# Transposing and normalising a group's weighed sums in two halves, as two entries of the ring of banks, in an attention and mixture-of-experts kernel

## The chip, the cores and the metric

The kernel runs on one core of a Trainium2 chip. The metric is the device time of one execution in microseconds (us). Engines are named as in the profile: PE is TensorE, DVE VectorE, ACT ScalarE, POOL GpSimd, and SP issues most DMAs.

## The reference, cut to what matters

Four sequences of 512 tokens with 128 features go through one block: a modulated layer norm, attention with 16 heads of 8 features, an output projection, a second norm, and a mixture of 8 experts of which each token takes two.

```
h = layernorm(x) * (1 + ca) + sa
k, q, v = h @ Wk, h @ Wq, h @ Wk            # 16 heads of 8 features
attn = softmax((q * scale) @ (k * scale).T) # 512 x 512 for each sequence and head
x = x + ga * ((attn @ v) @ Wo + bo)
h = layernorm(x) * (1 + cb) + sb
x = x + gb * ffn(h)                         # top 2 of 8 experts, exact GELU, 128 -> 512 -> 128
```

## The kernel before, in words

Attention is worked in 16 groups (`GROUPS`): a sequence and four of its heads each. A group has 8 units (`UNITS`, the loop over `s`). In a unit TensorE computes two blocks of scores (L1321, keys by queries, kind "sc"), the score maxima of one query tile of the group two ahead (L1310, into `mxp`, two buffers), and two halves of a key tile's weighed sum (L1337, into `pv`), three units behind the scores. ScalarE takes the exponential of every block of scores (L837). VectorE reduces the maxima of every unit (L989, `max_unit`); a buffer of `mxp` is free when its reduction is done, so maxima u wait for reduction u - 2.

`vcur` holds the values with a column of ones behind, so a weighed sum of a head carries its denominator. When a group's sums are complete, ScalarE copies them from `pv` to `o_sb` (L790, in unit 2 of the next group, and TensorE begins the next sums only then). In unit 4 TensorE turns `o_sb` in four transposes of 128 x 128 (`turn_out`, L1351) into one bank, and VectorE normalises it (`normalise`): a reciprocal of the 16 denominators of each partition (L996) and a product (L998) into `attn`. When a sequence's four groups are in `attn`, `turn_attn` (L1358) transposes them in unit 6 of the next group, and `out_proj` (L1366) follows.

The order of the work is written out by hand: every engine runs through the same loop over groups and units and calls what `extras(G, s)` lists. All of these results go through three PSUM banks, `ring_ps`, handed out in turn: `ring` lists all entries in the order in which TensorE writes them, and `take(kind, n)` lets TensorE write entry p only when entry p - 3 is emptied, which is told by a semaphore of the engine that reads it (`emptied`; for "o" it is `attn_r`, raised by `normalise`). Engines execute in order: what stands behind a waiting instruction waits too. Behind the last group come `turn_out`, the first transpose of the experts' rows (kind "xb", L1433) and the projection of the last sequence.

VectorE has more to do in some groups: `add_y` and `stats_2` (groups 4 and 5, and the like of the later sequences), `choose` and `place`, which pick and number the experts (group 6, and again in 10 and 14). Groups 14 and 15 have no maxima, since none are two groups ahead.

Of the kernel before, what the change touches and what calls it, by code (L numbers as in the profile page):

```python
# [37 lines left out]
P = 128  # L38
HEADS = 16
HG = 4  # L40
# [7 lines left out]
def build(nc, x, cT, wk, wqp, wkp, wo, bo, router_wT, w1b, w2T, b2, wmod, out):  # L48
    B, T, E = x.shape
    S = E // HEADS  # L50
    TT = T // P
    NT = B * TT
    GB = HEADS // HG
# [16 lines left out]
    GROUPS = B * GB  # L70
# [27 lines left out]
    with ExitStack() as ctx:  # L98
# [18 lines left out]
        attn = sb("attn", [P, NT, E])  # L117
# [21 lines left out]
        ident = sb("ident", [P, P])  # L139
# [30 lines left out]
        o_sb = sb("o_sb", [P, T])  # L170
        rden = sb("rden", [P, TT, HG])
# [53 lines left out]
        xb = [v_room[:, ROW * r:ROW * (r + 1)] for r in range(XR)]  # L225
# [78 lines left out]
        def extras(G, s):  # L304

            b, g = G // GB, G % GB
            todo = []
            if s == 3 and 0 <= G + 1 < GROUPS:
                todo.append(("m", G + 1))
            if s == 4 and G >= 1:  # L310
                todo.append(("o", G - 1))
            if (G, s) in AHEAD:
                todo.append(AHEAD[(G, s)])
            if b >= 1 and (g, s) in BEHIND:
                todo.append((BEHIND[(g, s)], b - 1))
            return todo
# [4 lines left out]
        ring = [("xnT", 0)]  # L321
        for G in range(-2, GROUPS):
            for s in range(UNITS):
                if G >= 0:
                    ring += [("sc", NS * G + 2 * s), ("sc", NS * G + 2 * s + 1)]
                ring += extras(G, s)
        ring += [("o", GROUPS - 1), ("xb", 0)]
        for i in range(BLOCKS):
            for side in range(2):
                if (i, side) in LAST:  # L330
# [9 lines left out]
        def tiles(kind, n):  # L340

            return bank(kind, n)[:].rearrange("p (t e) -> p t e", e=P)
# [412 lines left out]
        def _(act):  # L755
# [30 lines left out]
            def o_copy(G):  # L786
                act.wait_ge(pv_done, 2 * TT * (G + 1))
                if G >= 1:
                    act.wait_ge(oT_ps, G)
                act.copy(o_sb[:], pv[:]).then_inc(o_r, 1)  # L790

            def a_copy(d):
# [46 lines left out]
            for G in range(-2, GROUPS):  # L839
                b, g = G // GB, G % GB  # L840
# [63 lines left out]
        def _(dve):  # L904
# [83 lines left out]
                    dve.wait_ge(mneg_r, G - 1)  # L988
                dve.tensor_reduce(mcol[G % 2][:, :, u], mxp[u % 2][:], AX_X, ALU.max, negate=True).then_inc(mx_used, 1)  # L989

            def normalise(G):
                b, g = G // GB, G % GB
                dve.wait_ge(oT_ps, G + 1)
                o = tiles("o", G).rearrange("p q (h c) -> p q h c", c=32)
                rd = rden[:].rearrange("p q (h o) -> p q h o", o=1)
                link(dve.reciprocal(rd, o[:, :, :, S:S + 1]))  # L996
                dst = attn[:, b * TT:(b + 1) * TT, HG * S * g:HG * S * (g + 1)].rearrange("p q (h s) -> p q h s", s=S)
                dve.tensor_tensor(dst, o[:, :, :, 0:S], rd.broadcast_to((P, TT, HG, S)), ALU.mult).then_inc(attn_r, 1)  # L998

            def add_y(d):  # L1000

# [133 lines left out]
            for G in range(-2, GROUPS):  # L1135
                b, g = G // GB, G % GB
# [68 lines left out]
            expert = load_experts(dve, mybir.EngineType.DVE, 0, 0, FULL)  # L1205
            pick_w1(0)
            pick_w1(1)
            normalise(GROUPS - 1)
            keep_dest(0)
            for i in range(BLOCKS + 1):  # L1210
                last_batch(i, 0)
# [29 lines left out]
        def _(pe):  # L1241
# [5 lines left out]
            def take(kind, n):  # L1247

                place = place_of[(kind, n)]
                if place >= len(ring_ps):  # L1250
                    was, m = ring[place - len(ring_ps)]
                    pe.wait_ge(emptied[was], m if was in "qk" else m + 1)
# [94 lines left out]
            def turn_out(G):  # L1347
                take("o", G)
                pe.wait_ge(o_r, G + 1)
                for t in range(TT):  # L1350
                    last = pe.transpose(tiles("o", G)[:, t, :], o_sb[:, P * t:P * (t + 1)], ident[:])  # L1351
                last.then_inc(oT_ps, 1)

            def turn_attn(d):
                take("aT", d)
                pe.wait_ge(attn_r, GB * (d + 1))
# [71 lines left out]
            turn_out(GROUPS - 1)  # L1428

            def turn_block(i):  # L1430
                pe.wait_ge(xb_in[i % XR], 16 * (i // XR + 1))
# [83 lines left out]
```

## Time and profile before

| | |
|---|---|
| median of 3 runs | 324.81 us (324.49 to 327.86) |
| profiled execution | 326.64 us, span 324.2 us, mean granted clock 0.956 |
| PE, matmuls | 279.8 us busy, 86% |
| DVE | 247.6 us, 76% |
| ACT | 225.4 us, 70% |
| POOL | 181.2 us, 56% |
| DMA queues | 31.10 MB, 96 GB/s on average |

The span runs from the first to the last instruction; the profiled execution's own time lies 2.4 us over it. Attention fills the stretch from about 49 to 230 us, the experts what follows. A share of busy time is an average over stages with different limits; what a small move costs is read from the order in time of the engines in one group. In a row of the order in time, merged instructions show their number behind x, and the brackets tell how long the engine stood idle before them and what released it. Matmuls overlap, so their durations are longer than the distance of their starts.

### The profile page before, as it was taken

The page shows a single profiled execution, that of the slowest core. Times are in us where ns is not written, and L with a number is a line of the kernel's source. Part 1 is how long each engine was busy: PE and PEld are TensorE (multiplying, and loading weights), DVE is VectorE, ACT ScalarE, POOL GpSimd, SP SyncE. Part 2 cuts the span into 40 slices and gives each one's busy share as a digit, 9 for nine tenths or more (in the row PEclk, how much of TensorE's full clock was granted, in tenths as well). Part 3 has the DMA queues.
Part 4 walks back from the last instruction along what each step waited for, and adds up shares of the span by engine and source line. Part 5 has one row for each costly group of instructions (what it writes and reads, how often), then busy time and mean ns, then how long its engine had stood idle before and what let it go on. Part 6 is the DMA issues. An engine that isn't in the chain of part 4 may idle for free.

```text
span 324.2 us, 7635 instructions
## 1 busy us (share of the span) xinstructions
PE 279.8 (86%) x2507; PEld 150.8 (47%) x2507; DVE 247.6 (76%) x536; ACT 225.4 (70%) x534; POOL 181.2 (56%) x277
## 2 busy tenths in 40 slices
PE   1837999899998988998988998998799999999920
PEld 1532442223223332233332232333599999999920
DVE  5547699899998989989889989753277856554694
ACT  1330349999998768987779987799565766677661
POOL 6362188949767625785425605365044777765560
PEclk9995799999999999999899999999999999999985
DMA  6111434421043213336414520334411524310606
GB/s 186 41 48 41 155 95 150 133 74 48 18 136 109 68 54 85 95 94 193 128 45 140 150 68 0 103 115 149 107 35 35 132 83 137 96 59 19 217 3 194
DMA packets 31958, 31.10 MB, mean 96 GB/s; under 512 B 5567, under 2 KB 24835, under 8 KB 31920
## 3 DMA queue, kind: packets, MB, share of 16 engines
q1 hardware_dynamic: 29088, 26.04, 28.0%
q0 software_dynamic: 2400, 4.28, 4.1%
q8 instruction: 20, 0.33, 0.4%
q10 hardware_dynamic: 432, 0.30, 0.4%
q14 instruction: 18, 0.15, 0.1%
HBM read 16.69 MB, written 12.60 MB: 90 GB/s over the span
## 4 chain that ended last, share of the span: by engine, by line
PE 61%; DVE 13%; ACT 7%; POOL 5%; issue 4%; DMA 4%; ACTq 4%; SPq 1%; DVEq 0%; POOLq 0%
PE pv L1337 15%; PE mxp L1454 9%; PE mxp L1442 9%; PE ring L1321 8%; PE mxp L1310 6%; DVE mcol L989 5%; ACTq L351 4%; ACT probs L837 3%; PE ring L1351 3%; PE ring L1270 3%; ACT o_sb L790 2%; PE ring L1366 1%; PE ring L1381 1%; PE mxp L1270 1%; PE ring L1433 1%
## 5 line engine op out<-in xcount | busy, mean ns | idle before, releaser
L989 DVE TENSOR_REDUCE mcol<-mxp 128x2 f32<-128x1024 f32 x128 | 149.2, 1220 | 16.7 <-PE mxp L1310 16.0
L837 ACT ACTIVATE probs<-ring 128x512 f32<-128x512 f32 x256 | 138.9, 600 | 21.6 <-PE ring L1321 19.0
L1337 PE MATMUL pv<-probs,vcur 128*32 128x256 f32 x1024 | 82.2, 394 | 5.0 <-ACT o_sb L790 4.2
L1310 PE MATMUL mxp<-ks,qs 48*128 48x512 bf16 x256 | 73.3, 397 | 10.6 <-DMA ks<-parts_k 5.4
L1321 PE MATMUL ring<-qs,ks 51*128 51x512 bf16 x256 | 78.2, 385 | 1.2 <-DVE attn L998 0.9
L682 POOL DMA_INDIRECT y_scr<-probs,dest x39 | 41.1, 1054 | 24.3 <-DVE dest L1152 15.0
L1337 PEld LDWEIGHTS pv<-probs,vcur 128*32 128x32 f32 x1024 | 20.9, 108 | 55.2 <-issue 36.3
L862 ACT ACTIVATE g_sb<-mxp,w_blk 128x128 f32<-128x128 f32 x156 | 44.7, 376 | 2.2 <-PE mxp L1442 2.1
L675 POOL DMA_INDIRECT slots_scr<-h2c,pos x32 | 31.8, 995 | 17.8 <-DVE pos L1055 7.8
L1442 PE MATMUL mxp<-xbT,w_blk 128*128 128x128 f32 x312 | 41.4, 276 | 0.4 <-ACT xbT L870 0.4
L1442 PEld LDWEIGHTS mxp<-xbT,w_blk 128*128 128x128 f32 x312 | 38.0, 192 | 0.6 <-ACT xbT L870 0.6
L1321 PEld LDWEIGHTS ring<-qs,ks 51*128 51x128 bf16 x256 | 17.0, 94 | 41.9 <-ACT probs L837 24.3
L870 ACT COPY xbT<-ring 128x128 f32<-128x128 f32 x39 | 10.4, 266 | 24.1 <-PE ring L1433 23.9
L1168 DVE TENSOR_TENSOR probs<-mxp,b_row 128x128 f32<-128x128 f32 x39 | 11.4, 292 | 20.1 <-PE mxp L1454 18.9
L1162 DVE COPY w_blk<-w_all 128x1028 f32 (+1 forms) x39 | 22.8, 587 | 1.9 <-issue 1.5
L1454 PE MATMUL mxp<-w_blk,g_sb 128*128 128x128 f32 x176 | 23.4, 276 | 0.3 <-ACT g_sb L862 0.3
L605 POOL CAST mneg<-mcol 128x16 bf16<-128x16 f32 x16 | 3.1, 196 | 36.3 <-DVE mcol L989 35.8
L1310 PEld LDWEIGHTS mxp<-ks,qs 48*128 48x128 bf16 x256 | 13.5, 94 | 21.0 <-DVE mcol L989 11.5
L1454 PEld LDWEIGHTS mxp<-w_blk,g_sb 128*128 128x128 f32 x176 | 21.4, 192 | 0.5 <-ACT g_sb L862 0.5
L574 POOL COPY vcur<-v_all 128x128 f32<-128x128 f32 x16 | 4.6, 289 | 24.8 <-PE pv L1337 24.8
L1454 PE MATMUL mxp<-w_all,g_sb 128*128 x136 | 18.1, 276 | 0.0
L1454 PEld LDWEIGHTS mxp<-w_all,g_sb 128*128 128x128 f32 x136 | 16.6, 192 | 0.1
(202 smaller groups left out, 330.9 us busy)
## 6 DMA issues: line engine op xcount, KB each, us to landing
q_scr<-parts_q SPq DMA_DIRECT2D x24, 128.0 KB
k_scr<-parts_k SPq DMA_DIRECT2D x24, 128.0 KB
ks<-k_scr SPq DMA_DIRECT2D x28, 96.0 KB, 2.2
qs<-q_scr SPq DMA_DIRECT2D x28, 96.0 KB, 2.3
v_all<-slots_scr SPq DMA_DIRECT2D x39, 64.5 KB, 1.9
w_all<-in_w1b SPq DMA_DIRECT2D x8, 258.0 KB
w_all<-in_w2T SPq DMA_DIRECT2D x8, 256.0 KB
probs<-y_scr SPq DMA_DIRECT2D x8, 256.0 KB, 3.5
```

The costliest lines, as they stand in the source:

```text
L351: engine.dma_start(to[row:row + S], parts[n][at:at + S * PAIRS, part[slot], :]).then_inc(done, 16)
L675: pool.indirect_dma_start(slots_scr, bass.IndirectOffsetOnAxis(ap=pos[d % 2][:, k:k + 1], axis=0), h2c[:, n, t, :], None).then_inc(ent_w[d ...
L682: pool.indirect_dma_start(y_scr, bass.IndirectOffsetOnAxis(ap=dest[:, i:i + 1], axis=0), yb[i % XR], None, bounds_check=2 * TOK - 1, oob_i ...
L837: act.activation(probs[:, kt, j, :], bank("sc", NS * G + n)[:], ACT.Exp, scale=EXP_SCALE).then_inc(p_ready, 1)
L862: last = act.activation(g_sb[i % 2][:, P * f:P * (f + 1)], hp[i % 2][:, P * f:P * (f + 1)], ACT.Gelu, bias=w_blk[i % WR][:, FF + f:FF + f ...
L989: dve.tensor_reduce(mcol[G % 2][:, :, u], mxp[u % 2][:], AX_X, ALU.max, negate=True).then_inc(mx_used, 1)
L1162: dve.tensor_copy(w_blk[i % WR][:, 0:n], w_all[:, bass.ds(expert[i] * WX, n)]).then_inc(w1_r, 1)
L1310: last = pe.matmul(mxp[u % 2][:, a, :], qs[g][rows, pr, P * qt:P * (qt + 1)], ks[g][rows, pr, :], start=True, stop=True)
L1321: pe.matmul(bank("sc", NS * G + n)[:], ks[g][rows, pr, P * kt:P * (kt + 1)], qs[g][rows, pr, :], start=True, stop=True).then_inc(sc_ready, 1)
L1337: last = pe.matmul(pv[32 * j:32 * (j + 1), cols], vcur[G % 2][:, kt, j, :], probs[:, kt, j, cols], start=kt == 0 and c == 0, stop=kt == TT ...
L1442: last = pe.matmul(hp[i % 2][:, P * f:P * (f + 1)], w_blk[i % WR][:, P * f:P * (f + 1)], xbT[i % 2][:], start=True, stop=True)
L1454: last = pe.matmul(y, g_sb[i % 2][:, P * f:P * (f + 1)], w2, start=f == 0, stop=f == FC - 1)
```

## The change

`extras` now lists two entries for the sums of a group, the first in unit 4 and the second in unit 5; each covers two of the four tiles of 128 queries. `turn_out(n)` transposes two tiles into a bank of its own, and `normalise(n)` takes the reciprocal of 8 denominators and multiplies 64 elements of each partition. The ring has one more entry per group, and `oT_ps` and `attn_r` count halves. Behind the last group both halves follow each other.

```
--- before.py
+++ after.py
@@ -307,8 +307,8 @@
             todo = []
             if s == 3 and 0 <= G + 1 < GROUPS:
                 todo.append(("m", G + 1))
-            if s == 4 and G >= 1:
-                todo.append(("o", G - 1))
+            if s in (4, 5) and G >= 1:
+                todo.append(("o", 2 * (G - 1) + s - 4))
             if (G, s) in AHEAD:
                 todo.append(AHEAD[(G, s)])
             if b >= 1 and (g, s) in BEHIND:
@@ -324,7 +324,7 @@
                 if G >= 0:
                     ring += [("sc", NS * G + 2 * s), ("sc", NS * G + 2 * s + 1)]
                 ring += extras(G, s)
-        ring += [("o", GROUPS - 1), ("xb", 0)]
+        ring += [("o", 2 * GROUPS - 2), ("o", 2 * GROUPS - 1), ("xb", 0)]
         for i in range(BLOCKS):
             for side in range(2):
                 if (i, side) in LAST:
@@ -786,7 +786,7 @@
             def o_copy(G):
                 act.wait_ge(pv_done, 2 * TT * (G + 1))
                 if G >= 1:
-                    act.wait_ge(oT_ps, G)
+                    act.wait_ge(oT_ps, 2 * G)
                 act.copy(o_sb[:], pv[:]).then_inc(o_r, 1)
 
             def a_copy(d):
@@ -988,14 +988,18 @@
                     dve.wait_ge(mneg_r, G - 1)
                 dve.tensor_reduce(mcol[G % 2][:, :, u], mxp[u % 2][:], AX_X, ALU.max, negate=True).then_inc(mx_used, 1)
 
-            def normalise(G):
+            def normalise(n):
+
+
+                G, m = n // 2, TT // 2
                 b, g = G // GB, G % GB
-                dve.wait_ge(oT_ps, G + 1)
-                o = tiles("o", G).rearrange("p q (h c) -> p q h c", c=32)
-                rd = rden[:].rearrange("p q (h o) -> p q h o", o=1)
+                rows = slice(b * TT + m * (n % 2), b * TT + m * (n % 2 + 1))
+                dve.wait_ge(oT_ps, n + 1)
+                o = tiles("o", n)[:, 0:m].rearrange("p q (h c) -> p q h c", c=32)
+                rd = rden[:, m * (n % 2):m * (n % 2 + 1)].rearrange("p q (h o) -> p q h o", o=1)
                 link(dve.reciprocal(rd, o[:, :, :, S:S + 1]))
-                dst = attn[:, b * TT:(b + 1) * TT, HG * S * g:HG * S * (g + 1)].rearrange("p q (h s) -> p q h s", s=S)
-                dve.tensor_tensor(dst, o[:, :, :, 0:S], rd.broadcast_to((P, TT, HG, S)), ALU.mult).then_inc(attn_r, 1)
+                dst = attn[:, rows, HG * S * g:HG * S * (g + 1)].rearrange("p q (h s) -> p q h s", s=S)
+                dve.tensor_tensor(dst, o[:, :, :, 0:S], rd.broadcast_to((P, m, HG, S)), ALU.mult).then_inc(attn_r, 1)
 
             def add_y(d):
 
@@ -1205,7 +1209,8 @@
             expert = load_experts(dve, mybir.EngineType.DVE, 0, 0, FULL)
             pick_w1(0)
             pick_w1(1)
-            normalise(GROUPS - 1)
+            for n in (2 * GROUPS - 2, 2 * GROUPS - 1):
+                normalise(n)
             keep_dest(0)
             for i in range(BLOCKS + 1):
                 last_batch(i, 0)
@@ -1344,16 +1349,18 @@
                 pe.transpose(bank("m", G)[:].bitcast(BF16)[0:PARTS * NS, 0:P], mneg[G % 2][:].rearrange("p a i n -> p (a i n)"),
                              identb[:]).then_inc(mT_ps, 1)
 
-            def turn_out(G):
-                take("o", G)
+            def turn_out(n):
+                G, m = n // 2, TT // 2
+                take("o", n)
                 pe.wait_ge(o_r, G + 1)
-                for t in range(TT):
-                    last = pe.transpose(tiles("o", G)[:, t, :], o_sb[:, P * t:P * (t + 1)], ident[:])
+                for t in range(m):
+                    at = P * (m * (n % 2) + t)
+                    last = pe.transpose(tiles("o", n)[:, t, :], o_sb[:, at:at + P], ident[:])
                 last.then_inc(oT_ps, 1)
 
             def turn_attn(d):
                 take("aT", d)
-                pe.wait_ge(attn_r, GB * (d + 1))
+                pe.wait_ge(attn_r, 2 * GB * (d + 1))
                 for t in range(TT):
                     last = pe.transpose(tiles("aT", d)[:, t, :], attn[:, d * TT + t, :], ident[:])
                 last.then_inc(aT_ps, 1)
@@ -1425,7 +1432,8 @@
             expert = load_experts(pe, mybir.EngineType.PE, 0, 0, FULL)
             for n in range(UNITS * GROUPS - WEIGH_AT, 2 * TT * GROUPS):
                 weigh(n)
-            turn_out(GROUPS - 1)
+            for n in (2 * GROUPS - 2, 2 * GROUPS - 1):
+                turn_out(n)
 
             def turn_block(i):
                 pe.wait_ge(xb_in[i % XR], 16 * (i // XR + 1))
```

TensorE, units 4, 5 and 6 of group 2, before (L1321 scores, L1310 maxima, L1337 weighed sums, L1351 the transposes; the semaphores that a row waits for stand in brackets, `mrow_r` and `p_ready` being ScalarE's, `mx_used` and `attn_r` VectorE's):

```order
L1351 MATMUL ring<-ident,o_sb 128x128 [waits o_r,mrow_r]
L1351 MATMUL ring<-ident,o_sb 128x128 x3
L1321 MATMUL ring<-qs,ks 128x512 [waits p_ready]
L1310 MATMUL mxp<-ks,qs 128x512 [waits mx_used]
L1310 MATMUL mxp<-ks,qs 128x512
L1321 MATMUL ring<-qs,ks 128x512 [waits p_ready]
L1337 MATMUL pv<-probs,vcur 32x256 [waits p_ready]
L1337 MATMUL pv<-probs,vcur 32x256 x3
L1321 MATMUL ring<-qs,ks 128x512 [waits attn_r]
```

The same place now (the lines are L1326, L1315, L1342 and L1358):

```order
L1358 MATMUL ring<-ident,o_sb 128x128 [waits o_r,mrow_r]
L1358 MATMUL ring<-ident,o_sb 128x128
L1326 MATMUL ring<-qs,ks 128x512 [waits p_ready]
L1315 MATMUL mxp<-ks,qs 128x512 [waits mx_used]
L1315 MATMUL mxp<-ks,qs 128x512
L1326 MATMUL ring<-qs,ks 128x512 [waits p_ready]
L1342 MATMUL pv<-probs,vcur 32x256 [waits p_ready]
L1342 MATMUL pv<-probs,vcur 32x256 x3
L1358 MATMUL ring<-ident,o_sb 128x128 [waits o_r,attn_r]
L1358 MATMUL ring<-ident,o_sb 128x128
L1326 MATMUL ring<-qs,ks 128x512 [waits p_ready]
```

Two transposes stay where the four were; the other two stand ahead of the scores of unit 6, and the wait for `attn_r`, which those scores had, is now the second pair's. The next wait for `attn_r` is that of the first score of unit 7.

VectorE in group 6, before: the reductions L989, `place` (L1046 to L1055), and the normalising (L996, L998) with the reduction that follows:

```order
L989 TENSOR_REDUCE mcol<-mxp 128x2 [waits mx_ready] x2
L1046 TENSOR_TENSOR run<-ring,run 128x8 [waits px_ps]
L1047 TENSOR_TENSOR slots<-ring,run 128x32 [waits dchain]
L1050 TENSOR_TENSOR hslots<-hot,slots 128x64 [waits dchain]
L1052 TENSOR_REDUCE posf<-hslots 128x8 [waits dchain]
L1055 CAST pos<-posf 128x8 [waits dchain]
L989 TENSOR_REDUCE mcol<-mxp 128x2 [waits mx_ready] x2
L996 RECIPROCAL rden<-ring 128x16 [waits oT_ps]
L998 TENSOR_TENSOR attn<-ring,rden 128x4x32 [waits dchain]
L989 TENSOR_REDUCE mcol<-mxp 128x2 [waits mx_ready] x3
```

The same place now (`place` is L1050 to L1059, the normalising L1000 and L1002):

```order
L1059 CAST pos<-posf 128x8 [waits dchain]
L989 TENSOR_REDUCE mcol<-mxp 128x2 [waits mx_ready] x2
L1000 RECIPROCAL rden<-ring 128x8 [waits oT_ps]
L1002 TENSOR_TENSOR attn<-ring,rden 128x2x32 [waits dchain]
L989 TENSOR_REDUCE mcol<-mxp 128x2 [waits mx_ready]
L1000 RECIPROCAL rden<-ring 128x8 [waits oT_ps]
L1002 TENSOR_TENSOR attn<-ring,rden 128x2x32 [waits dchain]
L989 TENSOR_REDUCE mcol<-mxp 128x2 [waits mx_ready] x2
```

One reduction stands between the two halves, and each half has its own wait for the transposes (`oT_ps`).

## Rows read from the trace of the kernel before

**Rows 1.** the page, part 1: busy us, share of the span and instructions.

```profile
PE 279.8 (86%) x2507; PEld 150.8 (47%) x2507; DVE 247.6 (76%) x536; ACT 225.4 (70%) x534; POOL 181.2 (56%) x277
```

**Rows 2.** waits of TensorE: engine line waited for: us in total, times, longest.

```profile
PE mxp L1310 <- DVE mcol L989: 5.1, 7, 1.0
PE pv L1337 <- ACT o_sb L790: 4.2, 10, 0.7
...
PE ring L1321 <- DVE attn L998: 0.9, 2, 0.4
```

**Rows 3.** TensorE in time, quiet group: start us, us, instruction, xcount [idle before <-releaser].

```profile
74.79 0.66 PE L1351 MATMUL ring<-ident,o_sb 128*128 128x128 f32 x4
75.38 0.39 PE L1321 MATMUL ring<-qs,ks 51*128 51x512 bf16 x1
...
76.48 0.39 PE L1321 MATMUL ring<-qs,ks 51*128 51x512 bf16 x1
...
83.05 0.64 PE L1337 MATMUL pv<-probs,vcur 128*32 128x256 f32 x8 [0.41 <-ACT o_sb L790]
...
84.89 0.66 PE L1351 MATMUL ring<-ident,o_sb 128*128 128x128 f32 x4
```

**Rows 4.** the line of the transposes: duration ns min/median/max, first and last start.

```profile
L1351 PE MATMUL ring<-ident,o_sb x64: 272/273/477, 64.7 to 230.2; 128*128 128x128 f32 x64
```

**Rows 5.** VectorE in time, the same quiet group.

```profile
84.43 1.23 DVE L989 TENSOR_REDUCE mcol<-mxp 128x2 f32<-128x1024 f32 x1 [0.40 <-PE mxp L1310]
85.59 0.26 DVE L996 RECIPROCAL rden<-ring 128x16 f32<-128x16 f32 x1
```

**Rows 6.** ScalarE in time, the same quiet group.

```profile
75.80 6.63 ACT L837 ACTIVATE probs<-ring 128x512 f32<-128x512 f32 x12 [0.61 <-PE ring L1321]
82.31 0.59 ACT L790 COPY o_sb<-pv 128x512 f32<-128x512 f32 x1
```

**Rows 7.** ScalarE in time, group 14.

```profile
215.01 5.99 ACT L837 ACTIVATE probs<-ring 128x512 f32<-128x512 f32 x12 [0.55 <-PE ring L1321]
```

**Rows 8.** TensorE in time, group 6.

```profile
120.61 0.66 PE L1351 MATMUL ring<-ident,o_sb 128*128 128x128 f32 x4
...
122.86 0.39 PE L1321 MATMUL ring<-qs,ks 51*128 51x512 bf16 x1 [0.45 <-DVE attn L998]
...
123.97 0.39 PE L1321 MATMUL ring<-qs,ks 51*128 51x512 bf16 x1
```

**Rows 9.** VectorE in time, groups 6 and 7.

```profile
122.23 0.25 DVE L996 RECIPROCAL rden<-ring 128x16 f32<-128x16 f32 x1
122.52 0.29 DVE L998 TENSOR_TENSOR attn<-ring,rden 128x128 f32<-128x128 f32 x1
122.72 8.01 DVE L989 TENSOR_REDUCE mcol<-mxp 128x2 f32<-128x1024 f32 x7
130.93 1.23 DVE L989 TENSOR_REDUCE mcol<-mxp 128x2 f32<-128x1024 f32 x1 [0.20 <-PE mxp L1310]
```

**Rows 10.** VectorE's forms: names shapes xcount | busy us, mean ns | idle before.

```profile
L998 DVE TENSOR_TENSOR attn<-ring,rden 128x128 f32<-128x128 f32 x16 | 4.7, 292 | 0.6
L996 DVE RECIPROCAL rden<-ring 128x16 f32<-128x16 f32 x16 | 4.1, 255 | 9.4 <-PE ring L1351 9.4
...
L1050 DVE TENSOR_TENSOR hslots<-hot,slots 128x64 f32<-128x64 f32 x4 | 0.9, 226 | 0.6 <-DVE slots L1047 0.6
...
L947 DVE RECIPROCAL sig<-sig 128x4 f32<-128x4 f32 x1 | 0.2, 178 | 0.0
```

**Rows 11.** VectorE in time, group 5.

```profile
108.65 0.25 DVE L996 RECIPROCAL rden<-ring 128x16 f32<-128x16 f32 x1
```

**Rows 12.** TensorE in time, group 5.

```profile
110.59 0.39 PE L1321 MATMUL ring<-qs,ks 51*128 51x512 bf16 x1
```

**Rows 13.** TensorE in time, behind the last group.

```profile
231.20 0.63 PE L1358 MATMUL ring<-ident,attn 128*128 128x128 f32 x4 [0.66 <-DVE attn L998]
```

**Rows 14.** one stretch: us, busy by engine, granted clock, DMA share, GB/s.

```profile
152.00:156.40 4.40, 4.40 (x30) 1.25 (x32) 3.35 (x3) 1.94 (x4) 4.09 (x5) 0.61 0.37 104
```

More of the change, by code:

```diff
@@ L309, in extras @@
                 todo.append(("m", G + 1))
-            if s == 4 and G >= 1:
-                todo.append(("o", G - 1))
+            if s in (4, 5) and G >= 1:
+                todo.append(("o", 2 * (G - 1) + s - 4))
             if (G, s) in AHEAD:
@@ L326, in build @@
                 ring += extras(G, s)
-        ring += [("o", GROUPS - 1), ("xb", 0)]
+        ring += [("o", 2 * GROUPS - 2), ("o", 2 * GROUPS - 1), ("xb", 0)]
         for i in range(BLOCKS):
@@ L788, in o_copy @@
                 if G >= 1:
-                    act.wait_ge(oT_ps, G)
+                    act.wait_ge(oT_ps, 2 * G)
                 act.copy(o_sb[:], pv[:]).then_inc(o_r, 1)
@@ L989, in max_unit, with normalise @@
                 dve.tensor_reduce(mcol[G % 2][:, :, u], mxp[u % 2][:], AX_X, ALU.max, negate=True).then_inc(mx_used, 1)
-            def normalise(G):
+            def normalise(n):
+                G, m = n // 2, TT // 2
                 b, g = G // GB, G % GB
-                dve.wait_ge(oT_ps, G + 1)
-                o = tiles("o", G).rearrange("p q (h c) -> p q h c", c=32)
-                rd = rden[:].rearrange("p q (h o) -> p q h o", o=1)
+                rows = slice(b * TT + m * (n % 2), b * TT + m * (n % 2 + 1))
+                dve.wait_ge(oT_ps, n + 1)
+                o = tiles("o", n)[:, 0:m].rearrange("p q (h c) -> p q h c", c=32)
+                rd = rden[:, m * (n % 2):m * (n % 2 + 1)].rearrange("p q (h o) -> p q h o", o=1)
                 link(dve.reciprocal(rd, o[:, :, :, S:S + 1]))
-                dst = attn[:, b * TT:(b + 1) * TT, HG * S * g:HG * S * (g + 1)].rearrange("p q (h s) -> p q h s", s=S)
-                dve.tensor_tensor(dst, o[:, :, :, 0:S], rd.broadcast_to((P, TT, HG, S)), ALU.mult).then_inc(attn_r, 1)
+                dst = attn[:, rows, HG * S * g:HG * S * (g + 1)].rearrange("p q (h s) -> p q h s", s=S)
+                dve.tensor_tensor(dst, o[:, :, :, 0:S], rd.broadcast_to((P, m, HG, S)), ALU.mult).then_inc(attn_r, 1)
             def add_y(d):
@@ L1207, in _ @@
             pick_w1(1)
-            normalise(GROUPS - 1)
+            for n in (2 * GROUPS - 2, 2 * GROUPS - 1):
+                normalise(n)
             keep_dest(0)
@@ L1345, in turn_max, with turn_out @@
                              identb[:]).then_inc(mT_ps, 1)
-            def turn_out(G):
-                take("o", G)
+            def turn_out(n):
+                G, m = n // 2, TT // 2
+                take("o", n)
                 pe.wait_ge(o_r, G + 1)
-                for t in range(TT):
-                    last = pe.transpose(tiles("o", G)[:, t, :], o_sb[:, P * t:P * (t + 1)], ident[:])
+                for t in range(m):
+                    at = P * (m * (n % 2) + t)
+                    last = pe.transpose(tiles("o", n)[:, t, :], o_sb[:, at:at + P], ident[:])
                 last.then_inc(oT_ps, 1)
@@ L1355, in turn_attn @@
                 take("aT", d)
-                pe.wait_ge(attn_r, GB * (d + 1))
+                pe.wait_ge(attn_r, 2 * GB * (d + 1))
                 for t in range(TT):
@@ L1427, in _ @@
                 weigh(n)
-            turn_out(GROUPS - 1)
+            for n in (2 * GROUPS - 2, 2 * GROUPS - 1):
+                turn_out(n)
             def turn_block(i):
```

## The prediction

> **What bounds the kernel now.** I read the page first, then the waits of TensorE, then one group of heads in order of time on TensorE, VectorE and ScalarE, then the groups in which TensorE waits for the normalising. Groups of heads are numbered as in the code, 0 to 15; what is transposed and normalised in group G is the weighed sums of group G-1.
>
> TensorE is busy for 86% of the span [rows 1]. Its waits during attention are few: 5.1 us for the row maxima, 4.2 us for `o_sb`, and 0.9 us in two places for `attn`, the wait that this change touches [rows 2].
>
> A quiet group (from the transposes at 74.79 to those at 84.89) has a period of 10.10 us [rows 3]. TensorE works without a gap in it except for 0.41 us ahead of 83.05, for `o_sb`; a unit takes 76.48 - 75.38 = 1.10 us and the four transposes 75.38 - 74.79 = 0.59 us. VectorE is idle for 0.40 us of the period, ahead of the reduction at 84.43 [rows 5]: its work is 10.10 - 0.40 = 9.70 us. ScalarE waits 0.61 us for the scores behind the transposes, then follows TensorE without a gap until it copies `o_sb` [rows 6]. Its own pitch is faster: twelve exponentials take 6.63 us here, and 5.99 us late in the kernel, where TensorE has no maxima to compute [rows 6, 7]. So in a quiet group each 0.01 us of TensorE counts, and VectorE has 0.40 us to give.
>
> In groups 6 and 10 VectorE is behind, since it also chooses experts. There the normalising starts at 122.23, 1.62 us after the transposes at 120.61, and the first score of unit 6 waits 0.45 us for its bank, until 122.86 [rows 8, 9]. Group 10 repeats this; these are the two waits of [rows 2].
>
> **The change part by part.**
>
> *The transposes, in two pairs.* Their number stays. One takes 273 ns [rows 4] and four reach 0.66 us [rows 3], so they start (0.66 - 0.27) / 3 = 0.13 us apart, and from the start of the last to the next work are 0.59 - 3 x 0.13 = 0.20 us. A pair then costs 0.13 + 0.20 = 0.33 us and two pairs 0.66 us: 0.07 us more per group, for a second passage from transposes to scores. The bounds are 0 (a pair costs half of the four) and 0.20 us (the second passage in full). I take 0.07, which comes from the very rows.
>
> *The normalising, in two halves.* Each group gets one more reciprocal and one more product. The whole one starts at 122.23, its product at 122.52, the next reduction at 122.72: 0.49 us in all, 0.29 + 0.20 [rows 9]. The reciprocal takes 255 ns for 16 elements and 178 ns for 4, so some 204 ns for 8; a product of 64 elements takes 226 ns against 292 ns for 128 [rows 10]. A half thus holds VectorE for (0.29 - 0.05) + (0.20 - 0.07) = 0.37 us, and is written 0.24 + 0.23 = 0.47 us after its start; two halves hold it for 0.74 us, 0.25 us more per group. Bounds: nothing more (halves that cost half), and 0.49 us more (a half that costs as much as the whole). I take 0.25, since the rows of smaller shapes are nearest. In a quiet group the 0.40 us of idle time cover it: 9.70 + 0.25 = 9.95 us against a period of 10.17. If that cover were gone, it would cost up to 0.25 us in each of 13 groups, 3.2 us.
>
> The rule that speaks against this change is in the Trainium skill, VectorE: DVE Perf Modes, section "Rules for kernel authors": keep the number of operations small. By that rule alone, with the 0.25 us of these rows, 16 groups would add 4 us. The trace puts VectorE's idle time beside the added operations, and the measurement decides.
>
> *The new wait: the second pair for the first half.* With three banks the second pair may take its bank only when `attn` of the first half is written. Behind it on TensorE stand the scores and maxima of unit 6, and with them ScalarE. A release takes some 0.05 us: the product of [rows 9] ends at 122.52 + 0.29 = 122.81, and TensorE goes on at 122.86 [rows 8].
>
> In a quiet group (times of [rows 3] and [rows 5], the latter a period of 10.10 earlier) the normalising starts at 85.59 - 10.11 = 75.48. The first half is written by 75.95, and the second pair has its turn at 74.79 + 0.33 + 1.10 = 76.22: no wait. VectorE's next reduction runs from 75.85 to 76.98 (seven take 8.01 us, so 1.13 us apart, [rows 9]); the second half is written by 77.45, and the first score of unit 7, which now needs it, has its turn at 76.22 + 0.33 + 1.10 = 77.65: no wait. The turning of a whole batch (`turn_attn`, at the end of unit 6 in groups 4, 8 and 12) has its turn at that same place, so it does not wait either.
>
> Group 6: the first half is written by 122.70, so the second pair starts at 122.75 and the scores of unit 6 at 123.08, 0.22 us later than now. On VectorE the next reduction runs from 122.60 to 123.73, the second half is written by 124.20, and the score of unit 7 goes at 124.25, against 123.97 [rows 8]: **0.28 us later**. The old wait of 0.45 us is not removed: it moves ahead of the second pair, where TensorE comes to it sooner. What is late next on VectorE is covered, for the most part, by 0.20 us of idle time before 130.93 [rows 9].
>
> Groups 5 and 13: the normalising starts at 108.65 [rows 11], the second half is written by 108.65 + 0.37 + 1.13 + 0.47 = 110.62, and the score of unit 7 goes at 110.67 against 110.59 [rows 12]: 0.08 us.
>
> Groups 14 and 15 have no maxima, and ScalarE sets the pace. Its idle time of 0.55 us behind the transposes [rows 7] shrinks by 0.26 us at the first pair, and comes back at the second: nothing.
>
> Behind the last group nothing lies between the pairs. The first half can start 2 x 0.13 = 0.26 us earlier, and the two are written 0.37 + 0.47 = 0.84 us after that instead of 0.58: `turn_attn`, which waits 0.66 us there [rows 13], goes when it did.
>
> **Sum:** nine groups (1 to 4, 7 to 9, 11, 12) at 0.07 us are 0.63; two at 0.28 are 0.56; two at 0.08 are 0.16. Together **+1.35 us**. The profiled execution took 326.64 us; by its rows the changed kernel would take 328.0. That execution was 1.8 us over the median of 324.81, and it holds a stretch of 4.40 us with a granted clock of 0.61 [rows 14], worth up to 4.40 x 0.39 = 1.7 us. The change is the same against either, so against the median: **326.2 us**.
>
> **Rivals.**
>
> *Half of ScalarE's idle time is won.* ScalarE waits 0.61 us behind the transposes of each group [rows 6]. If its chain set the period, the shorter first pair would give 0.26 us back in 13 groups: 3.4 us, 321.4 us. For it: the copy of `o_sb`, for which TensorE waits, stands at the end of that chain. Against it: the second pair takes back at unit 6 what the first gave, and from there ScalarE only follows.
>
> *Nothing measurable.* The second passage costs nothing (its lower bound), and only the waits move: 0 to 0.7 us, 324.8 to 325.5 us. This is also the case in which the change does not do what it seems to: no transpose leaves TensorE.
>
> *VectorE becomes the bound.* If a half costs nearly as much as a whole, VectorE has 9.70 + 0.49 = 10.19 us of work in a period of 10.17, and falls behind in every group as it does now in two; a half of 0.48 us is the point from which it does. With such halves the second half of group 6 would be written by 122.23 + 0.49 + 1.13 + 0.58 = 124.43 and unit 7 go at 124.48, 0.51 us later than now. In all of 13 groups that is 6.6 us, 331.4 us; in groups 5, 6, 10 and 13 alone, with 0.07 to 0.13 us in the others, about 3 us, 327.8. For it: the reciprocals of 16 and of 4 elements differ by only 77 ns, so most of such an operation is fixed. Against it: a product of 64 elements was seen at 226 ns.
>
> **How the numbers follow.** About 1% (3.2 us) is what a measurement of this kernel can tell from no change. The forecast's mechanism has 0.55 (325.4 with the waits of groups 6 and 10 alone, 327.3 with the passage at 0.20 us); nothing measurable 0.18; ScalarE's gain 0.08; VectorE as the bound 0.13; and 0.06 for one stretch of low clock more or less, up to 1.7 us either way on top. The range, 323.9 to 328.9, reaches down to "nothing measurable" with half of a clock stretch, and up over the smaller VectorE case; it leaves out ScalarE's gain and the full VectorE case. Slower by over 1% (beyond 328.0): most of the VectorE case, half of the clock case, and the passage at its bound of 0.20 us in nine groups (+2.6 us) on top of a half of over 0.40 us: 0.17. Faster by over 1%: 0.07. Within 1%: 0.76.
>
> **What would show it.** A period of 10.17 us in quiet groups: the passage; 10.3 or more with no idle time left on VectorE: the bound has moved; 9.9 or less: ScalarE's gain. A reciprocal of 204 ns and a product of 226 ns: the halves. The second pair waiting 0.3 to 0.4 us for `attn` in groups 6 and 10, and not in quiet ones: the new wait. The prediction fails if a pair or a half costs other than the small shapes say, or if a release takes much longer than 0.05 us.

## The result and the profile after

The changed kernel took 328.46 us (median of 4 runs, 327.12 to 331.26), the kernel before, run beside it, 324.85 us (4 runs, 324.49 to 327.86): a ratio of 1.0109, with a 95% interval from 1.0055 to 1.0163. A second set of runs of the same kernel gave 1.0114 (1.0057 to 1.0171). It is slower, as forecast, but by some 3.5 us instead of 1.35; whether by more than 1% lies inside the intervals. Ratios here and below are taken over the faster runs alone, without those that lie over 1.5% above the fastest of the same kernel, so a ratio can differ from that of two medians. The profiled execution took 331.26 us, with a span of 328.6 us and a mean granted clock of 0.953.

The page of the changed kernel, part 1 (busy us, share of the span, instructions), answers to [rows 1]; TensorE is 3.0 us busier with the same 2507 instructions:

```profile
PE 282.8 (86%) x2507; PEld 150.8 (46%) x2507; DVE 250.8 (76%) x568; ACT 226.2 (69%) x534; POOL 181.9 (55%) x277
```

Its waits of TensorE (engine, line, waited for: us in total, times, longest), against [rows 2]:

```profile
PE mxp L1315 <- DVE mcol L989: 5.1, 7, 1.0
PE pv L1342 <- ACT o_sb L790: 3.7, 9, 0.7
...
PE ring L1326 <- DMA qs<-mrow: 1.3, 1, 1.3
...
PE ring L1358 <- DVE attn L1002: 0.7, 2, 0.3
```

The two waits for `attn` are the second pair's (L1358) now, 0.3 us each. Most other waits stand as they were, so the time went elsewhere.

TensorE in time, a quiet group, against [rows 3]. L1358 are the transposes, L1326 the scores:

```profile
77.70 0.44 PE L1358 MATMUL ring<-ident,o_sb 128*128 128x128 f32 x2
78.07 0.39 PE L1326 MATMUL ring<-qs,ks 51*128 51x512 bf16 x1
...
79.17 0.44 PE L1358 MATMUL ring<-ident,o_sb 128*128 128x128 f32 x2
79.54 0.39 PE L1326 MATMUL ring<-qs,ks 51*128 51x512 bf16 x1
...
86.11 0.64 PE L1342 MATMUL pv<-probs,vcur 128*32 128x256 f32 x8 [0.41 <-ACT o_sb L790]
...
87.96 0.44 PE L1358 MATMUL ring<-ident,o_sb 128*128 128x128 f32 x2
```

The period is 87.96 - 77.70 = 10.26 us, 0.15 more than the 10.10 to 10.11 of before. A unit still takes 79.17 - 78.07 = 1.10 us, the wait for `o_sb` is still 0.41 us, and a pair takes 78.07 - 77.70 = **0.37 us**. Two pairs are 0.74 where the four were 0.59: the whole of the 0.15.

VectorE in the same group, against [rows 5]:

```profile
77.23 1.23 DVE L989 TENSOR_REDUCE mcol<-mxp 128x2 f32<-128x1024 f32 x1 [0.37 <-PE mxp L1315]
78.37 0.20 DVE L1000 RECIPROCAL rden<-ring 128x8 f32<-128x8 f32 x1
78.60 0.22 DVE L1002 TENSOR_TENSOR attn<-ring,rden 128x64 f32<-128x64 f32 x1
78.75 1.22 DVE L989 TENSOR_REDUCE mcol<-mxp 128x2 f32<-128x1024 f32 x1
```

And before, a period ahead of [rows 5]:

```profile
75.48 0.26 DVE L996 RECIPROCAL rden<-ring 128x16 f32<-128x16 f32 x1
...
76.02 8.02 DVE L989 TENSOR_REDUCE mcol<-mxp 128x2 f32<-128x1024 f32 x7
```

A half holds VectorE for 78.75 - 78.37 = 0.38 us (forecast 0.37). The whole normalising held it 76.02 - 75.48 = 0.54 us here, against the 0.49 that the prediction read in group 6, so two halves add about 0.2 us in a quiet group and not 0.25. VectorE's work is now 10.26 - 0.37 = 9.89 us (before 9.70), and 0.37 us of idle time is still left: it fell only from 0.40, since the period grew by 0.15.

Group 6, TensorE and one row of VectorE, against [rows 8] and [rows 9]:

```profile
124.12 0.44 PE L1358 MATMUL ring<-ident,o_sb 128*128 128x128 f32 x2
...
124.75 0.10 PEld L1315 LDWEIGHTS mxp<-ks,qs 48*128 48x128 bf16 x2 [0.17 <-DVE mcol L989]
...
126.26 0.44 PE L1358 MATMUL ring<-ident,o_sb 128*128 128x128 f32 x2 [0.33 <-DVE attn L1002]
...
127.77 0.39 PE L1326 MATMUL ring<-qs,ks 51*128 51x512 bf16 x1
...
134.70 1.23 DVE L989 TENSOR_REDUCE mcol<-mxp 128x2 f32<-128x1024 f32 x1 [0.20 <-PE mxp L1315]
```

(PEld is the loading of weights that goes ahead of a matmul.) From the transposes to the score of unit 7 it is 3.65 us, against 123.97 - 120.61 = 3.36: 0.29 us more. Group 10 repeats it. Most of it stays: VectorE's idle time of 0.20 us ahead of 134.70 is as long as before, and the whole period of groups 6 and 10 grew from 10.79 to 11.04 us, 0.25 us. In groups 5 and 13 the stretch from the transposes to the score of unit 7 grew from 2.81 to 2.95 us.

Groups 14 and 15, TensorE:

```profile
217.45 0.44 PE L1358 MATMUL ring<-ident,o_sb 128*128 128x128 f32 x2
...
226.81 0.44 PE L1358 MATMUL ring<-ident,o_sb 128*128 128x128 f32 x2
...
233.91 0.63 PE L1358 MATMUL ring<-ident,o_sb 128*128 128x128 f32 x4 [0.79 <-ACT o_sb L790]
```

From the first row to 226.81 it is 9.36 us, and from there to 233.91 7.10 us. Before, the same points stood 9.08 and 6.72 us apart (214.00, 223.08, 229.80): 0.28 and 0.38 us more, where nothing was forecast. ScalarE there, against [rows 7]:

```profile
218.24 1.09 ACT L837 ACTIVATE probs<-ring 128x512 f32<-128x512 f32 x2 [0.33 <-PE ring L1326]
219.65 5.08 ACT L837 ACTIVATE probs<-ring 128x512 f32<-128x512 f32 x10 [0.32 <-PE ring L1326]
```

The one idle time of 0.55 us has become two, 0.65 us together (0.10 more), and twelve exponentials in two stretches take 1.09 + 5.08 = 6.17 us instead of 5.99 (0.18 more): the 0.28 us.

**Sum of the two traces:** nine quiet groups at 0.15 are 1.35, groups 6 and 10 at 0.29 are 0.58, groups 5 and 13 at 0.14 are 0.28, groups 14 and 15 0.66, and `turn_attn` behind the last group 0.03. Together **+2.9 us**, or 0.9%, inside the interval; by whole periods, with 0.25 us for groups 6 and 10, it is 2.8. By spans the two differ by 4.4 us, because their low-clock stretches differ. The 152 to 156 us stretch of [rows 14] is absent after, which takes 1.5 us off; the changed kernel has one ahead of 60 us, with a granted clock of 0.50 (1.2 GHz, the lower of its two levels) from 53 to 59 us, seen here in a wider window (window, length, busy us of the engines, granted clock, DMA share, GB/s):

```profile
54.00:66.00 12.00, 11.59 (x105) 2.46 (x101) 9.86 (x9) 9.42 (x19) 8.98 (x14) 0.79 0.38 119
```

With the 1.3 us wait for `qs` (in the waits above), which stands just ahead of it, it puts the first transposes at 67.44 us instead of 64.68, ahead of anything the change touches. It is not the change's: e5_behind_m, which takes the same time as the kernel before, has the wait (1.2 us) and the low clock there too and starts its transposes at 66.04 us. The trace of the kernel before is the one without that stretch.

### The profile page after: what moved, and what is told of

Its sections match the earlier page's. It is cut to its first block, busy times and chain, and to the rows that moved or that the text cites. A ratio compares the mean times of both kernels' runs of the same rounds, so it can differ in the third digit from the quotient of the medians.

```text
span 328.6 us, 7683 instructions
## 1 busy us (share of the span) xinstructions
PE 282.8 (86%) x2507; PEld 150.8 (46%) x2507; DVE 250.8 (76%) x568; ACT 226.2 (69%) x534; POOL 181.9 (55%) x277
## 4 chain that ended last, share of the span: by engine, by line
PE 58%; DVE 12%; SPq 8%; ACT 7%; issue 5%; DMA 5%; POOL 3%; DVEq 0%; ACTq 0%; POOLq 0%
PE pv L1342 15%; PE mxp L1462 10%; PE mxp L1450 10%; PE ring L1326 9%; SPq L351 6%; DVE mcol L989 5%; PE mxp L1315 5%; ACT probs L837 4%; PE ring L1358 3%; SPq L388 2%; DMA k_scr<-parts_k 2%; ACT o_sb L790 1%; PE ring L1373 1%; PE ring L1441 1%; POOL slots_scr L675 1%
## 5 line engine op out<-in xcount | busy, mean ns | idle before, releaser
L989 DVE TENSOR_REDUCE mcol<-mxp 128x2 f32<-128x1024 f32 x128 | 150.4, 1219 | 18.0 <-PE mxp L1315 17.3
L1342 PE MATMUL pv<-probs,vcur 128*32 128x256 f32 x1024 | 82.7, 396 | 5.0 <-ACT o_sb L790 3.7
L1315 PE MATMUL mxp<-ks,qs 48*128 48x512 bf16 x256 | 73.2, 399 | 11.2 <-DMA ks<-parts_k 6.0
L1326 PE MATMUL ring<-qs,ks 51*128 51x512 bf16 x256 | 79.3, 388 | 1.5 <-DMA qs<-mrow 1.3
L682 POOL DMA_INDIRECT y_scr<-probs,dest x39 | 41.9, 1074 | 23.5 <-DVE dest L1156 13.5
L1342 PEld LDWEIGHTS pv<-probs,vcur 128*32 128x32 f32 x1024 | 20.9, 108 | 54.8 <-issue 35.5
L1326 PEld LDWEIGHTS ring<-qs,ks 51*128 51x128 bf16 x256 | 18.5, 94 | 39.0 <-ACT probs L837 17.8
L1315 PEld LDWEIGHTS mxp<-ks,qs 48*128 48x128 bf16 x256 | 13.6, 94 | 22.4 <-DVE mcol L989 12.3
```

The source lines that it names most:

```text
L682: pool.indirect_dma_start(y_scr, bass.IndirectOffsetOnAxis(ap=dest[:, i:i + 1], axis=0), yb[i % XR], None, bounds_check=2 * TOK - 1, oob_i ...
L1315: last = pe.matmul(mxp[u % 2][:, a, :], qs[g][rows, pr, P * qt:P * (qt + 1)], ks[g][rows, pr, :], start=True, stop=True)
L1326: pe.matmul(bank("sc", NS * G + n)[:], ks[g][rows, pr, P * kt:P * (kt + 1)], qs[g][rows, pr, :], start=True, stop=True).then_inc(sc_ready, 1)
L1342: last = pe.matmul(pv[32 * j:32 * (j + 1), cols], vcur[G % 2][:, kt, j, :], probs[:, kt, j, cols], start=kt == 0 and c == 0, stop=kt == TT ...
```

## The experiments

Nine kernels were run, in two groups of four and one alone, each with the kernel before beside it (medians 325.53, 326.38 and 326.88 us). "Period" is that of a quiet group.

**e1_pairs: only the transposes.** Two transposes ahead of unit 4's weighed sums and two behind, in one bank; VectorE and the ring as before.

```
+                    if s == 4 and G >= 1:
+                        turn_out(G - 1, range(0, TT // 2))
...
-                        work[kind](n)
+                        if kind == "o":
+                            turn_out(n, range(TT // 2, TT))
+                        else:
+                            work[kind](n)
```

> Kernel before with only TensorE's order changed: in unit 4 two of the four transposes stand ahead of the weighed sums and two behind them, in the same bank; one normalising, one entry of the ring. Theory A (each further passage between scores or sums and transposes costs TensorE 0.15 us, since a pair takes 0.37 us and the four 0.59): the period of quiet groups goes from 10.10 to 10.25 us, and the kernel to about +2 us. Theory B (the further operations of VectorE cost): no change, 10.10 us. Theory C (one more entry makes the ring of three banks tighter): no change, 10.10 us.

It took 327.59 us, ratio 1.0083 (1.0049 to 1.0117). TensorE in time, a quiet group of e1_pairs:

```profile
77.14 0.44 PE L1352 MATMUL ring<-ident,o_sb 128*128 128x128 f32 x2
77.50 0.64 PE L1337 MATMUL pv<-probs,vcur 128*32 128x256 f32 x8
78.07 0.44 PE L1352 MATMUL ring<-ident,o_sb 128*128 128x128 f32 x2
78.44 0.39 PE L1321 MATMUL ring<-qs,ks 51*128 51x512 bf16 x1
...
87.39 0.44 PE L1352 MATMUL ring<-ident,o_sb 128*128 128x128 f32 x2
```

The period is 10.25 to 10.26 us with VectorE untouched: the passage alone makes the whole rise of quiet groups, whether scores or weighed sums lie between the pairs. In groups 6 and 10 nothing is lost here (period 10.79, as before): the passage shortens the wait for `attn` from 0.45 to 0.34 us.

**e2_halves: only the normalising.** One bank, four transposes together, two half reciprocals and products back to back.

```
+                for h in range(2):
+                    rows = slice(b * TT + m * h, b * TT + m * (h + 1))
...
+                    dve.tensor_tensor(dst, o[:, :, :, 0:S], rd.broadcast_to((P, m, HG, S)), ALU.mult).then_inc(attn_r, 1)
```

> Kernel before with only VectorE changed: the whole bank is transposed at once, and normalised in two halves directly one behind the other (two reciprocals, two products); one entry of the ring. Theory A: quiet groups keep 10.10 us, since VectorE's idle time covers 0.25 us; groups 6 and 10, where TensorE waits 0.45 us for the normalising, wait 0.2 to 0.3 us longer; in all +0.5 us. Theory B: quiet groups become 0.1 to 0.25 us longer, +2 us or more. Theory C: no change at all.

It took 328.53 us, ratio 1.0059 (1.0015 to 1.0102). Its period is 10.11 to 10.12 us: VectorE's idle time covers the added operations in quiet groups. Its waits of TensorE:

```profile
PE ring L1324 <- DVE attn L1001: 1.4, 2, 0.7
PE ring L1361 <- DVE attn L1001: 0.9, 1, 0.9
```

Where VectorE is behind, in groups 6 and 10, the wait grows from 0.45 to 0.70 us, the 0.25 us the prediction gave the halves, and the period to 11.04 us as in the change; the wait of `turn_attn` behind the last group grows from 0.66 to 0.9 us. What the same operations cost depends on the idle time beside them. With small gains elsewhere the trace accounts for some 1 us (expected was 0.5), while the ratio says 1.9 us with an interval from 0.5 to 3.3: consistent, but no proof of the size.

**e3_two_banks: both entries of the ring in unit 4.**

```
-            if s in (4, 5) and G >= 1:
-                todo.append(("o", 2 * (G - 1) + s - 4))
+            if s == 4 and G >= 1:
+                todo += [("o", 2 * (G - 1)), ("o", 2 * (G - 1) + 1)]
```

> The changed kernel with both entries of a group in unit 4: four transposes in a row into two banks, two halves of the normalising in a row. This keeps the additional entry of the ring and the additional operations, and takes away the second passage on TensorE. Theory A: quiet groups at 10.10 us, the kernel within 0.5 us of the one before. Theory B and Theory C: it stays at the level of the changed kernel (quiet groups 10.26 us); C allows it to be slower still, since two entries in a row leave one bank for the scores.

It took 332.41 us, ratio 1.0218 (1.0160 to 1.0276). The four transposes stand together again, and yet the period is 10.49 us: theory A (10.10) missed, and the reason that theory C had given, two adjacent entries that leave one bank for the scores, holds for this kernel. So this run does not isolate the second passage; e1_pairs does. TensorE in time, a quiet group of e3_two_banks:

```profile
78.59 0.65 PE L1358 MATMUL ring<-ident,o_sb 128*128 128x128 f32 x4
79.18 0.39 PE L1326 MATMUL ring<-qs,ks 51*128 51x512 bf16 x1
...
79.78 0.39 PE L1326 MATMUL ring<-qs,ks 51*128 51x512 bf16 x1
```

And VectorE, with TensorE's weight load for the second score block:

```profile
79.50 0.22 DVE L1002 TENSOR_TENSOR attn<-ring,rden 128x64 f32<-128x64 f32 x1
79.77 0.09 PEld L1326 LDWEIGHTS ring<-qs,ks 51*128 51x128 bf16 x1 [0.49 <-DVE attn L1002]
```

The second score block of unit 5 is the third entry behind the first half, so it takes that half's bank. It starts 0.60 us behind the first instead of 0.23, at 79.78, just behind the product that ends at 79.50 + 0.22 = 79.72. The 0.37 us between lie on the path of every group. The change itself does not pay this: there the second half is the entry that takes the first half's bank, 1.47 us after it.

**e0_change: the changed kernel once more.**

> The changed kernel again, unaltered, with more rounds. The groups in time give 9 x 0.15 + 2 x 0.29 + 2 x 0.14 for groups 1 to 13 and about 0.7 for groups 14 and 15, together +2.9 us. If that is all, the ratio is 1.008 to 1.010, and the 2.7 us that lie ahead of the first transposes in the first profile (a stretch of lower clock between 54 and 64 us) are not there again.

It took 328.82 us, ratio 1.0114 (1.0057 to 1.0171). The period is 10.26 again, group 14 takes 9.36 us again, and group 15 7.06. From the transposes of group 5 to those of group 7, and again from 9 to 11, it takes 0.7 us more than in the first trace, with the granted clock low in windows that the first trace has at full clock, the one around group 6 being:

```profile
118.00:128.00 10.00, 9.17 (x83) 2.52 (x81) 9.30 (x31) 6.68 (x15) 4.08 (x6) 0.83 0.10 33
```

The same kernel has its low-clock stretches in different places, so spans of single traces do not price this change; periods at full clock do. One part of the expectation missed: the low clock ahead of the first transposes was there again (they start at 66.99 us).

The runs on record allow a comparison at equal clock. Those with a mean granted clock of 0.959 to 0.961 have spans of 325.1, 325.2 and 325.3 us with the change, and of 322.1, 322.2, 322.6, 322.9 and 323.4 us without it: 2.6 us between the middle ones, near the 2.8 of the periods.

**e8_three_runs: the dose.** The transposes of e1_pairs in three runs of 1, 1 and 2, the middle one inside the weighed sums of unit 4.

```
+                    if between is not None and j == HG // 2:
+                        turn_out(between, range(1, 2))
```

> The kernel of e1_pairs with the transposes in three runs instead of two: one ahead of the weighed sums of unit 4, one in the middle of them, two behind; the same bank, one normalising. Theory A by dose: every further run adds about 0.15 us, so quiet groups take 10.40 us (10.10 with one run, 10.26 with two). If the second run had cost something of another kind (its place, not its number), quiet groups stay near 10.26 us.

It took 338.26 us (median of 2 runs, 335.57 and 340.94, too few for a ratio). The period is 10.95 us where 10.40 was expected. TensorE in time:

```profile
77.49 0.33 PE L1354 MATMUL ring<-ident,o_sb 128*128 128x128 f32 x1
77.75 0.63 PE L1339 MATMUL pv<-probs,vcur 128*32 128x256 f32 x4
78.30 0.33 PE L1354 MATMUL ring<-ident,o_sb 128*128 128x128 f32 x1
78.56 0.63 PE L1339 MATMUL pv<-probs,vcur 128*32 128x256 f32 x4
79.12 0.44 PE L1354 MATMUL ring<-ident,o_sb 128*128 128x128 f32 x2
79.49 0.39 PE L1321 MATMUL ring<-qs,ks 51*128 51x512 bf16 x1
```

The transposes take 0.26 + 0.26 + 0.37 = 0.89 us, 0.30 over the four together, as the dose said: one, two and four take 0.26, 0.37 and 0.59 us, which is 0.15 for the run and 0.11 for each. The miss is the other side of the cut: the eight matmul rows of the weighed sums (the profile has two for each of the program's four), 0.57 us in one piece, take 0.55 and 0.56 us for four each. Cutting them costs 0.54 us, and 0.30 + 0.54 = 0.84 is the rise of the period.

**e5_behind_m: the four transposes in unit 3**, directly behind the transposes of the row maxima (kind "m"), to see whether two runs of transposes share one passage.

```
-            if s == 4 and G >= 1:
+            if s == 3 and G >= 1:
                 todo.append(("o", G - 1))
```

> Kernel before with the whole of the group's transposes one unit earlier, directly behind the transpose of the maxima (unit 3), and the normalising one unit earlier with it. Theory A, turned round: one passage between transposes and scores fewer, so quiet groups take 9.95 to 10.0 us, and the wait of 0.45 us in groups 6 and 10 goes too, since VectorE normalises after one reduction less; in all 2 us faster. Rival (the position does not matter, only the number of transposes does): 10.10 us, and the kernel within 0.5 us of before.

It took 326.46 us, ratio 0.9989 (0.9954 to 1.0023), with a period of 10.11 us. The transposes of the maxima still take 0.17 us and the four still 0.59: the fixed share is paid behind other transposes too, and putting them there saves nothing. The wait for `attn` in groups 6 and 10, which was expected to go, stayed: 0.9 us in two places. The rival, that only the number of transposes matters, was right.

**e6_copy_first: ScalarE copies `o_sb` between the two exponentials of unit 2**, to attack the 0.41 us wait of the quiet groups.

```
-                        exp(G, 2 * s + 1)
...
+                    if G >= 0:
+                        exp(G, 2 * s + 1)
```

> Kernel before with one move on ScalarE: the copy of o_sb stands between the two exponentials of unit 2 instead of behind them. TensorE waits 0.41 us for this copy in quiet groups. The weighed sums end some 0.2 us before the copy starts now, so if that wait is on the path the period falls by 0.15 to 0.3 us, to 9.8 to 9.95 us, the kernel by 2 to 4 us. Rival: the exponential behind the copy is late for its own bank, and the time comes back as a wait of the next scores: 10.10 us.

It took 329.52 us, ratio 1.0080 (1.0040 to 1.0121), with a period of 10.38 us. TensorE in time:

```profile
75.26 0.64 PE L1338 MATMUL pv<-probs,vcur 128*32 128x256 f32 x8 [0.26 <-ACT o_sb L790]
75.83 0.24 PE L1345 MATMUL ring<-identb,mneg 128*48 128x128 bf16 x1
76.16 0.39 PE L1322 MATMUL ring<-qs,ks 51*128 51x512 bf16 x1
76.65 0.39 PE L1322 MATMUL ring<-qs,ks 51*128 51x512 bf16 x1
```

The wait shrinks to 0.26 us, but the scores behind start 0.33 us after the small transposes instead of 0.17, and the second 0.49 us after the first instead of 0.23: by the order of the ring, the exponential that was put behind the copy frees its bank late. The wait moved into the ring and grew.

**e7_both: e5_behind_m and e6_copy_first together.**

> Both moves together, e5_behind_m and e6_copy_first. If each takes something from TensorE's path alone, the gains add up: quiet groups 9.7 to 9.85 us. VectorE has 9.70 us of work in a quiet group and would then be the bound, so less than the sum of both is gained.

It took 325.70 us, ratio 0.9981 (0.9941 to 1.0021), with a period of 10.11 to 10.12 us where 9.7 to 9.85 was expected: not to be told from the kernel before. The 0.27 us that e6_copy_first lost alone are not lost here, and nothing is gained; why was not followed up. No version was found that beats both kernels.

**e9_whole_late: the change, but whole in groups 14 and 15.**

```
+        WHOLE = (13, 14)
...
+            items += [(G, 0, TT)] if G in WHOLE else [(G, 0, TT // 2), (G, TT // 2, TT)]
```

> The change as it is in the groups 0 to 12, with the weighed sums of the groups 13 and 14 (those that are transposed in the groups 14 and 15) transposed and normalised whole, as before. Both theories take the quiet groups at 10.26 us, as in the change, and the groups 5, 6, 10 and 13 too. Theory A (the 0.66 us that the groups 14 and 15 gained come from the halves in those two groups: 0.15 each for the second passage, the rest from scores that wait for an exp that the first pair did not cover): from the transposes of group 14 to those of group 15 9.08 us (9.36 with the halves), from those of group 15 to those behind the last group 6.72 (7.10), and the kernel some 0.65 us below the change. Rival B (the two groups gained from something that came in with the groups before them, a later phase of ScalarE or of the queues, and the halves cost only their passages): 9.08 + 0.13 = 9.21 and 6.72 + 0.23 = 6.95, the kernel 0.3 us below the change. Against the kernel before A gives +2.2 us, a ratio of 1.007.

It took 329.27 us, ratio 1.0084 (1.0042 to 1.0126). TensorE in time:

```profile
217.55 0.66 PE L1366 MATMUL ring<-ident,o_sb 128*128 128x128 f32 x4
...
226.64 0.66 PE L1366 MATMUL ring<-ident,o_sb 128*128 128x128 f32 x4
...
233.35 0.63 PE L1366 MATMUL ring<-ident,o_sb 128*128 128x128 f32 x4 [0.79 <-ACT o_sb L797]
```

The two stretches are 9.09 and 6.71 us, as theory A had them, while the quiet groups stay at 10.26. So the 0.66 us come from the halves in those two groups. The whole time alone can't show a difference of that size: its interval overlaps that of the change.

## Where the prediction was right and where not

**Direction and mechanism held.** TensorE, free of gaps in quiet groups, pays for the second passage; VectorE's idle time hides the halves except in groups 6 and 10; no quiet group waits for `attn`, and no whole batch but the last. The size did not hold: the time went up by more than twice the forecast, and the median lies inside the stated range only near its upper end, which had been drawn for VectorE's case. What fills the gap is a passage twice as dear, groups 14 and 15, and 0.7 us outside the traces; that the range holds it is in part luck.

**The halves: nearly right.** VectorE's forms of the changed kernel, against [rows 10] (names, shapes, count | busy us, mean ns | idle before):

```profile
L1002 DVE TENSOR_TENSOR attn<-ring,rden 128x64 f32<-128x64 f32 x32 | 7.2, 225 | 1.1
L1000 DVE RECIPROCAL rden<-ring 128x8 f32<-128x8 f32 x32 | 6.4, 200 | 8.6 <-PE ring L1358 8.6
```

Forecast were 226 and 204 ns. The rule to keep the number of VectorE's operations small (the Trainium skill, VectorE: DVE Perf Modes, "Rules for kernel authors") would have asked 4 us for 32 more of them; e2_halves shows 0.01 us at most per quiet group, and 0.25 in each of the two where VectorE is behind. The 0.25 us more per group was 0.2 in quiet groups, as shown above, where it costs nothing either way.

**Groups 6 and 10: the delay right, the wait by luck.** The score of unit 7 comes 0.29 us later, against 0.28: it hangs on VectorE's chain, which had been worked out. Of this, 0.25 us remain at the end of the group; VectorE's idle time of 0.20 us, which was to cover most of what is late on VectorE, did not shrink. The second pair waits 0.33 us, and the text had said 0.3 to 0.4; but by its own times the pair has its turn at 120.61 + 0.33 + 1.10 = 122.04 and starts at 122.75, 0.71 us late. It does start 126.26 - (124.12 + 0.37 + 1.10) = 0.67 us late, only half of this as a wait for `attn`. The other part lies in unit 5, where the maxima, come to sooner, wait for their reduction (the row at 124.75). No step of the prediction had that wait.

**"The transposes, in two pairs": the term that was mis-sized.** The prediction took 0.07 us a group and got 0.15. In groups 5 and 13 it had 0.08 us for a wait for `attn`; the longer passage outlasts that wait, and 0.14 came. It had worked out the distance of the starts as a mean, (0.66 - 0.27) / 3 = 0.13 us, and gave a pair one such mean distance. The 0.20 us from the last start to the next work were right. But a run is not even. The kernel before shows it, in the view of the line at the four of 74.79 (duration min/median/max in ns, first and last start):

```profile
L1351 PE MATMUL ring<-ident,o_sb x4: 273/273/328, 74.8 to 75.2; 128*128 128x128 f32 x4
```

And in its forms over the whole span (busy us, mean ns, idle before):

```profile
L1351 PE MATMUL ring<-ident,o_sb 128*128 128x128 f32 x64 | 10.6, 289 | 0.8 <-ACT o_sb L790 0.8
```

One of the four lasts 328 ns, 55 more than the 273 of the others; a run of one in e8_three_runs lasts 0.33 us too. The first transpose of each run is the long one, and the second starts later behind it by as much (0.165 us behind the first, then 0.11): (0.66 - 0.273 - 0.055) / 3 = 0.11 us apart otherwise. A pair then costs 0.59 - 2 x 0.11 = 0.37 us, which is what was measured. The median of [rows 4] hid it and the mean of 289 gave it away; in the changed kernel the mean is 299. The stated upper bound, 0.20 us, was nearer than the value taken. The Trainium skill (TensorE: Matmul & The Clock Gate, "Step-by-step: what each phase is for") says that in a row of matmuls the drain of one overlaps the fill of the next, which an isolated one can't use. The trace agrees in kind, with 0.26 us for a transpose by itself and 0.11 for each further one; that this overlap makes the 0.15 us was not tested, nor was the weight load of 0.14 us ahead of each transpose. That the types of the neighbours make it is ruled out: it is the same next to bf16 scores and between fp32 sums.

**"Groups 14 and 15 ... nothing": wrong by 0.66 us.** ScalarE's idle time did shrink at the first pair (0.55 to 0.33) and come back at the second (0.32), but not for nothing. The second score block of unit 5 needs the bank of an exponential that the four transposes used to outlast and a pair does not. TensorE's weight loads in group 15 show the wait:

```profile
227.47 0.09 PEld L1326 LDWEIGHTS ring<-qs,ks 51*128 51x128 bf16 x1 [0.21 <-ACT probs L837]
```

and the second pair then costs in full. In e1_pairs, where both pairs stand ahead of that block, group 14 gains 0.16 us, the passage alone. The prediction looked at ScalarE's idle time alone and not at which bank the next block takes.

**Behind the last group:** 0.03 us instead of nothing (1.43 us from the transposes to `turn_attn`, before 1.40, [rows 13]).

With these sizes the sum is 2.9 us. Over the forecast of 1.35 us it is 0.08 x 9 + 0.06 x 2 + 0.01 x 2 = 0.86 us for the passage and 0.66 + 0.03 = 0.69 us for the end of attention. The medians say 3.6 us; the 0.7 beyond the traces lies within the interval. At equal mean clock the runs differ by 2.6 us, so a different share of low-clock stretches may well make it, the prediction's clock case; whether the change itself brings more of them is open.

**The rivals.** ScalarE's gain would have lowered the period: it rose. VectorE as the bound would have used up its idle time: 0.37 us are left. That nothing changes is refuted by both intervals of the change, and by that of e1_pairs, which all lie above 1. Of the places where it would fail, the text had named this one: that a pair costs other than assumed.

## What to carry to other kernels

Before cutting a run of matmuls in two, price a run as a fixed share plus a share for each, from individual starts or from the mean beside the median, and price the run that is cut open as well. On an engine without gaps that fixed share is lost once for every cut, while extra small operations cost nothing where the engine has idle time beside them. With a ring of banks, follow which entry each moved step waits for: the ring decides what a shortened step gives back.

## What was not expected of the hardware

- At full granted clock four 128 x 128 transposes in fp32 take 0.59 us in one run, two 0.37, one 0.26: 0.15 us for each run and 0.11 for each transpose, the same between scores and weighed sums and behind other transposes.
- Four matmul rows of 128 x 256 in fp32 (weighed sums, 32 columns of weights each), cut off from the other four, take 0.55 us, nearly the 0.57 of all eight.
- The granted clock falls in stretches whose place differs between executions of one kernel (1.00 at 118 to 128 us in one, 0.83 in the other).
